# Two-layer attention and expert kernel: stage ends, loads, and layer 0's last normalisation

## The chip, the cores and the metric

The kernel runs on one core of one Trainium2 chip. The metric is the device time of one launch in microseconds (us), lower being better. Engines are named as in the profile: PE (TensorE), DVE (VectorE), ACT (ScalarE), POOL (GpSimd), SP (SyncE, which here only issues DMAs).

## The reference

Two transformer layers over x of 2 x 2048 tokens and 256 channels, 16 heads of 16 channels, in fp32:

```python
xn = _layernorm(x)
x = x + L0_attn(xn) + L0_ffn(xn)      # causal softmax attention with a rank-one bias; 4 experts, top 2
xn = _layernorm(x)
x = x + L1_attn(xn) + L1_ffn(xn)      # causal attention plus a masked second term; 8 experts, top 2, and a shared one
...
def _L0_ffn_ref(h, ...):
    g = softmax(layer_norm(h, rn_g, rn_b) @ router_w.T)
    top2_w, top2_idx = top_k(g, 2); top2_w = top2_w / (sum(top2_w) + 1e-08)
    hid = relu(layer_norm(h @ w1[e], ln_g, ln_b)); expert_out = hid @ w2[e]
    out = sum over the two chosen experts of expert_out * top2_w
    return layer_norm(out, on_g, on_b)
```

The last line of the first expert block is the normalisation with scale `on_g` and bias `on_b` that the change rewrites.

## The kernel before

Five stages follow each other, and each begins when every engine has finished the one before: prep0 (0 to about 177 us), layer 0 (to 1472), mid (to 1666), layer 1 (to 2940) and final. prep0 and mid normalise, project and write q, k and v to DRAM. A layer stage runs attention and the experts together.

**Attention** in a layer stage goes over 8 units u (4 groups of heads x 2 batches). For each unit SP loads QT and KZ (keys and queries of four heads) and V; all three are double buffered by u%2. PE computes `peaks` (L1555, whose row maxima DVE takes at L1380 and L1383), `scores` (L1521), ACT their exponential (L1314) into a ring of 3 quads `probs`, POOL masks the diagonal blocks (`causal`, L1270), and PE sums against V (L1536). In layer 0 a unit's pair is one QT load and four KZ loads; in layer 1 it is 12 loads of 16 partitions by 4 rows of 4 KB (L1072, L1074), and V comes as 4 loads of pieces of 64 bytes (L1085).

**Experts.** The router's softmax and top two (`top_two`, L507) stand at the end of prep0 and of mid. In the layer stage PE counts (L887), DVE turns the counts into slots (`route`, L896 to L929), SP loads the 32 tiles of rows (L1139), POOL scatters each into the slots `xs` by two indirect DMAs (L1283), and the experts read slots. The scatter of layer 1 goes into `xs1`, which `fill_slots` (L545) has zeroed by four DMAs of 2304 KB at layer 0's start. At the end of each layer comes the combine. In layer 0 it is, tile by tile (32 of them): two gathers on POOL (L1293), `mix` on DVE (L1456, L1457), the statistics (L1462 to L1465), `out_rstd` on POOL (L1297), `out_norm` on DVE (L1471), `gain` on POOL (scale L1301, bias L1303, in the one buffer `fo`), and a store by SP (L1229).

**The order.** Every engine of a layer stage works through a fixed list. `Plan` (L729) makes it at build time: each step is put into a lane of its engine with an assumed duration, the steps it comes after, and a time to landing, and `arrange` (L760) picks the step that can start first. A waiting step holds back everything behind it on its engine. SP's pair load is a step of the lane `store_y`, behind the store of the unit's last output. The order is fixed; the waits themselves are semaphores in the emitted code.

## Time and profile before

| | us |
|---|---|
| three runs | 3115.96, 3120.07, 3118.16 |
| median | 3118.16 |
| the profiled execution | 3114.55 |
| its span | 3112.8 |

| engine | busy us | share of span |
|---|---|---|
| PE | 2608.7 | 84% |
| DVE | 2313.7 | 74% |
| ACT | 1575.0 | 51% |
| POOL | 715.4 | 23% |

The mean granted TensorE clock was 0.932 of full speed, and DMA moved 124 GB/s on the mean. A row of the timeline gives start, duration, engine, line, operation, output and inputs, and in square brackets the idle time ahead with what ended it. A queue row (SPq, POOLq) is the time for which the engine was issuing DMAs, not the transfer.

### The profile page before, as it was taken

How to read it: one execution, taken by the hardware profiler on the slowest of the kernel's cores; microseconds unless marked ns; L12 is line 12 of the kernel's file. 1: busy time of each engine (PE TensorE's matmuls, PEld its weight loads, DVE VectorE, ACT ScalarE, POOL GpSimd, SP SyncE). 2: the span in 40 equal slices, each digit the busy share in tenths (PEclk: the TensorE clock that was granted, in tenths of full speed). 3: DMA queues.
4: the chain of work that ended last, by engine and by line, in shares of the span. 5: the costliest groups of instructions: out<-in, count | busy, mean ns of one | idle time of the engine just before them, and what ended most of it. 6: DMA issues, size and time to landing. Idle time of an engine off the chain costs nothing. (4 is left out here: it accounts for less than half of the span.)

```text
span 3112.8 us, 50366 instructions
## 1 busy us (share of the span) xinstructions
PE 2608.7 (84%) x16658; PEld 1268.6 (41%) x16658; DVE 2313.7 (74%) x5700; ACT 1575.0 (51%) x3344; POOL 715.4 (23%) x918
## 2 busy tenths in 40 slices
PE   3626999999999999882782689989999979798699
PEld 2412455444444444310551234434444434342288
DVE  4857888988868688854677688868888858583366
ACT  1413566666666666661331246546665646466411
POOL 3227110101010111576212440000000000005654
PEclk8858999999999999996996899989999989899899
DMA  7575343424342323122877733250527262623664
GB/s 250 201 251 183 106 153 126 123 91 123 106 123 91 121 91 110 57 69 70 275 252 139 160 117 50 33 79 25 94 89 128 89 121 77 114 64 117 178 186 135
DMA packets 447564, 386.28 MB, mean 124 GB/s; under 512 B 155602, under 2 KB 401011, under 8 KB 446291
## 3 DMA queue, kind: packets, MB, share of 16 engines
q1 hardware_dynamic: 434146, 347.61, 41.1%
q0 software_dynamic: 13168, 35.55, 3.5%
q8 instruction: 132, 2.16, 0.3%
q14 instruction: 118, 0.96, 0.1%
HBM read 245.93 MB, written 137.12 MB: 123 GB/s over the span
## 5 line engine op out<-in xcount | busy, mean ns | idle before, releaser
L1314 ACT ACTIVATE layer_probs<-layer_score 128x512 f32<-128x512 f32 (+3 forms) x2560 | 1259.8, 534 | 1025.3 <-PE layer_score L1521 920.0
L1380 DVE TENSOR_REDUCE layer_peaks<-layer_max 128x1 f32<-128x512 f32 x1536 | 968.9, 683 | 116.8 <-PE layer_max L1555 111.6
L1555 PE MATMUL layer_max<-layer_KZ,layer_QT 128*128 128x512 bf16 (+3 forms) x2560 | 804.1, 355 | 147.6 <-DMA layer_KZ<-kp 90.9
L1521 PE MATMUL layer_score<-layer_QT,layer_KZ 128*128 128x512 bf16 (+3 forms) x2560 | 811.5, 353 | 66.1 <-ACT layer_probs L1314 48.1
L1536 PE MATMUL layer_sums<-layer_probs,layer_V 128*32 128x512 f32 (+3 forms) x5120 | 581.6, 547 | 69.8 <-POOL layer_probs L1270 69.8
L1383 DVE CUSTOM_DVE_ANT_0 layer_max<-layer_max,layer_reach 128x128 f32<-128x128 f32 (+3 forms) x1024 | 481.9, 513 | 187.5 <-PE layer_max L1555 183.8
L1555 PEld LDWEIGHTS layer_max<-layer_KZ,layer_QT 128*128 128x128 bf16 x2560 | 231.0, 98 | 621.8 <-DVE layer_peaks L1380 186.8
L1270 POOL TENSOR_SCALAR_AFFINE_SELECT layer_probs<-layer_probs 128x512 f32<-128x512 f32 x256 | 163.8, 641 | 1246.1 <-ACT layer_probs L1314 1245.8
L1521 PEld LDWEIGHTS layer_score<-layer_QT,layer_KZ 128*128 128x128 bf16 x2560 | 241.4, 98 | 464.5 <-ACT layer_probs L1314 295.6
L1536 PEld LDWEIGHTS layer_sums<-layer_probs,layer_V 128*32 128x32 f32 x5120 | 116.9, 109 | 300.2 <-issue 244.5
L1623 PE MATMUL layer_work<-layer_w,layer_hT 128*128 128x256 f32 x536 | 157.8, 384 | 0.2 <-DVE layer_y L1423 0.2
L1275 POOL TENSOR_TENSOR layer_hrstd<-layer_hve,layer_half 128x1 f32<-128x1 f32 x67 | 36.3, 542 | 525.1 <-DVE layer_hve L1432 524.9
L1283 POOL DMA_INDIRECT xs<-layer_row_x,layer_slot_of x128 | 123.4, 964 | 143.1 <-DMA layer_row_x<-xn 110.8
L1383 DVE DVE_READ_ACCUMULATOR2_ANT layer_peaks<- 128x1 f32 x1024 | 143.6, 140 | 0.3
L1293 POOL DMA_INDIRECT layer_pair_y<-ys,layer_slot_of x128 | 123.6, 966 | 70.9 <-issue 24.8
L1605 PE MATMUL layer_work<-layer_w,layer_XT 128*128 128x512 f32 x268 | 139.6, 603 | 0.0
L2172 DVE TENSOR_TENSOR final_at<-final_prod_b,final_causal 128x1024 f32<-128x1024 f32 x64 | 75.4, 1219 | 50.5 <-PE final_prod_b L2255 50.5
L1623 PEld LDWEIGHTS layer_work<-layer_w,layer_hT 128*128 128x128 f32 x536 | 97.7, 191 | 26.5 <-issue 0.9
L1326 ACT ACTIVATE layer_hT<-layer_work,layer_ln 128x128 f32<-128x128 f32 x268 | 101.7, 472 | 5.9 <-PE layer_work L1615 4.1
L1414 DVE COPY layer_sumsT<-layer_sums 128x512 f32<-128x512 f32 x64 | 44.1, 688 | 53.2 <-PE layer_sums L1536 52.2
L2220 ACT COPY final_yT<-final_out_b 128x256 f32<-128x256 f32 x32 | 11.9, 373 | 137.9 <-PE final_out_b L2293 137.9
L1448 DVE SCALAR_TENSOR_TENSOR layer_ff_x<-layer_pair_y,layer_r_coef,layer_ff_x 128x256 f32<-128x256 f32 x32 | 16.0, 500 | 68.9 <-DMA layer_ff_x<-ff 36.9
(284 smaller groups left out, 2816.6 us busy)
## 6 DMA issues: line engine op xcount, KB each, us to landing
layer_w<-in_L_ffn_w SPq DMA_DIRECT2D x134, 512.0 KB, 4.2
layer_QT<-qp SPq DMA_DIRECT2D x48, 256.0 KB, 15.0
layer_KZ<-kp SPq DMA_DIRECT2D x48, 256.0 KB, 16.6
xs<-zeros SPq DMA_DIRECT2D x4, 2304.0 KB, 16.7
layer_eg<-in_L_ffn_experts_gate SPq DMA_DIRECT2D x72, 128.0 KB, 2.1
layer_eu<-in_L_ffn_experts_up SPq DMA_DIRECT2D x72, 128.0 KB, 2.3
layer_ed<-in_L_ffn_experts_down SPq DMA_DIRECT2D x72, 128.0 KB, 2.2
layer_slot_x<-xs SPq DMA_DIRECT2D x18, 512.0 KB, 4.6
```

The lines of the kernel that those rows point to most:

```text
L1270: nc.gpsimd.affine_select(out=edge, in_=edge, compare_op=ALU.is_ge, fill=0.0, base=0, pattern=[[0, 4], [1, P]], channel_multiplier=-1).the ...
L1283: nc.gpsimd.indirect_dma_start(d[f"xs{layer}"], at, row_x[ring][:], None).then_inc(scattered[ring], 16)
L1293: nc.gpsimd.indirect_dma_start(pair_y[t % 2][:, j, :], None, d[f"ys{layer}"], at).then_inc(gathered[t % 2], 16)
L1314: nc.scalar.activation(probs[:, m // 4 % QUADS, j, q0:TOK], score_b[m % SCORE_BANKS][:, q0:TOK], ACT.Exp)\
L1326: last = nc.scalar.activation(hT[n % 2][:, k], src[:, k * P:(k + 1) * P], ACT.Relu, bias=gain[:, 1, k:k + 1], scale=gain[:, 0, k:k + 1])
L1380: nc.vector.tensor_reduce(peaks[:, 4 * t + j, ch:ch + 1], max_b[k % MAX_BANKS][:], AX_X, ALU.max)\
L1383: nc.vector.tensor_tensor_reduce(max_b[k % MAX_BANKS][:, 0:w], max_b[k % MAX_BANKS][:, 0:w], reach[:, TOK - w:TOK], 1.0, MASKED, ALU.add, ...
L1521: nc.tensor.matmul(dst[:, q0:TOK], keys, queries, start=True, stop=True).then_inc(score_full, 1)
L1536: last = nc.tensor.matmul(sums_b[SLOT * j:SLOT * (j + 1), q0:TOK], V[u % 2][:, kt, SLOT * j:SLOT * (j + 1)], probs[:, q % QUADS, j, q0:TOK ...
L1555: nc.tensor.matmul(dst[:, 0:w], queries, keys, start=True, stop=True).then_inc(peak_full, 1)
L1605: last = nc.tensor.matmul(bank(("norm", n))[:], XT[n % 2][:, k], w1[n % WEIGHT_RING][:, k, :], start=k == 0, stop=k == KC - 1)
L1623: last = nc.tensor.matmul(bank(("slot taken", n))[:, 0:C], hT[n % 2][:, k], w2[n % WEIGHT_RING][:, k, :], start=k == 0, stop=k == PARTS - 1)
```

## The change

It does the following.

- `top_two` leaves prep0 and mid and becomes the step `choose` at the head of DVE's list in both layer stages. PE's `route` waits for it. In layer 0 the reciprocal root for it is taken on POOL there too.
- The four DMAs that zero `xs1` become 36 pieces (`fill`, 256 KB each), spread over layer 0's list of SP.
- The pair load gets a lane of its own and waits for the last score matmul of the unit two before. V is a step `values` apart from it.
- In layer 1, V comes as one DMA into `staged` in pieces of 256 bytes, and POOL spreads it (`values`). SP waits for the spread before the next staged load.
- In layer 1, the load of a token group (`group`, XT) waits for a matmul of the experts rather than for a store, in its own lane. Zeroed rows of QT and KZ are dropped: peaks contract 96 rows and scores 98; constants in KZ are set by POOL.
- In layer 0 some waits for memsets at the start of SP's list are narrowed to the loads that need them.
- In layer 0's combine, `gain` is gone. `out_norm` is two SCALAR_TENSOR_TENSOR instructions on DVE (with `on_g` and `on_b` as tensors), into one of two buffers `fo`.

The diff, cut to its core:

```diff
+            put("sp", "values", ("values", (u,)), 0.5, [("values", u - 1)] if u else [], ("staged", u), lands=8.0)
+            put("pool", "values", ("values", (u,)), 2.2, [("staged", u)] + ([("value", q - S.steps() - 1)] if u > 1 else []), ("values", u))
...
-                put("sp", "store_y", ("pair", (u + 2,)), 3.0 if turns == 1 else 8.0, [], ("pair", u + 2), lands=3.0)
+                put("sp", "pair", ("pair", (u + 2,)), 2.5 if turns == 1 else 6.0, [("scores", m - 1)], ("pair", u + 2), lands=8.0)
+            if g == S.GB - 1 and turns == 1 and u + 2 < S.HG * S.B:
+                put("sp", "values", ("values", (u + 2,)), 0.5, [("value", q - 1)], ("values", u + 2), lands=8.0)
...
-    put("pe", "route", ("route", ()), 0.7, [], ("counted",))
+    put("dve", "route", ("choose", ()), 14.0, [], ("picked",))
+    put("pe", "route", ("route", ()), 0.7, [("picked",)], ("counted",))
...
+        if n < S.S1 // 2:
+            put("sp", "fill", ("fill", (n,)), 0.5, [("turn_x", n)], None)
...
-        put("dve", "out_norm", ("out_norm", (t,)), 0.41, [("out_rstd", t)] + done("stored_ff", t - 1), ("normed", t))
-        put("pool", "gain", ("gain", (t,)), 1.5, [("normed", t)], ("gained", t))
-        put("sp", "store_ff", ("store_ff", (t,)), 0.5, [("gained", t)], ("stored_ff", t), lands=2.0)
+        put("dve", "out_norm", ("out_norm", (t,)), 1.2, [("out_rstd", t)] + done("stored_ff", t - 2), ("normed", t))
+        put("sp", "store_ff", ("store_ff", (t,)), 0.5, [("normed", t)], ("stored_ff", t), lands=2.0)
...
-                put("sp", "group", ("group", (c,)), 0.6, done("stored_ff", c - 2), ("group", c), lands=2.5)
+                put("sp", "group", ("group", (c,)), 0.6, [("up", x - S.KC - 1)], ("group", c), lands=4.0)
...
+                    if u == 0:
+                        sp.wait_ge(setup, 1)
+                        apart(sp, tick)
...
-                    for j in range(4):
-                        h = hg * 4 + j
-                        sp.dma_start(V[u % 2][:, :, SLOT * j:SLOT * j + HD],
-                                     d["xn1"][b * T:(b + 1) * T, h * HD:(h + 1) * HD].rearrange("(n p) e -> p n e", p=P))\
-                            .then_inc(v_in[u % 2], 16)
+                    if u:
+                        sp.wait_ge(v_spread, u)
+                        apart(sp, tick)
+                    sp.dma_start(staged[:], d["xn1"][b * T:(b + 1) * T, hg * 4 * HD:(hg + 1) * 4 * HD].rearrange("(n p) e -> p n e", p=P))\
+                        .then_inc(v_staged, 16)
...
-            if stack:
-                sp.wait_ge(setup, 3)
             load_pair(0)
             if stack:
                 for g in range(S.GB):
                     load_rows(0, g)
+                load_values(0)
...
-                sp.wait_ge(ones_set, 6)
-            load_values(0)
-            if not stack:
                 load_group(1)
             load_pair(1)
-            load_values(1)
             if stack:
+                load_values(1)
                 load_shared1(sp, a, keep)
-                fill_slots(sp, d["xs1"], keep["zeros"], filled)
...
                 elif kind == "pair":
                     u, = args
+                    sp.wait_ge(score_full, 4 * NQ * (u - 1))
+                    apart(sp, tick)
                     load_pair(u)
+                elif kind == "values":
+                    u, = args
+                    if stack:
+                        sp.wait_ge(value_done, NQ * (u - 1))
+                        apart(sp, tick)
                     load_values(u)
+                elif kind == "fill":
+                    n, = args
+                    sp.dma_start(d["xs1"][2 * n * P:2 * (n + 1) * P, :].rearrange("(n p) c -> p n c", p=P),
+                                 keep["zeros"][:].unsqueeze(1).broadcast_to([P, 2, C])).then_inc(filled, 16)
...
+            if stack:
+                nc.gpsimd.memset(half[:], -0.5).then_inc(ones_set, 1)
+                pool_e.wait_ge(ones_set, 1)
+                apart(pool_e, tick)
+                pool_e.wait_ge(gate_var, 1)
+                nc.gpsimd.tensor_tensor(row[1][:], row[0][:], half[:], ALU.pow).then_inc(gate_rstd, 1)
+                nc.gpsimd.memset(KZ[1][:], 0.0).then_inc(ones_set, 1)
...
+                if kind == "values":
+                    u, = args
+                    pool_e.wait_ge(v_staged, 16 * (u + 1))
+                    if u > 1:
+                        pool_e.wait_ge(value_done, NQ * (u - 1))
+                    nc.gpsimd.tensor_copy(V[u % 2][:].rearrange("p n (j e) -> p (n j) e", j=4)[:, :, 0:HD],
+                                          staged[:].rearrange("p n (j e) -> p (n j) e", j=4)).then_inc(v_spread, 1)
...
-                elif kind == "gain":
-                    t, = args
-                    pool_e.wait_ge(fo_ready, t + 1)
-                    nc.gpsimd.tensor_tensor(fo[:], fo[:], ong[:, 0], ALU.mult).then_inc(fo_chain, 1)
-                    pool_e.wait_ge(fo_chain, t + 1)
-                    nc.gpsimd.tensor_tensor(fo[:], fo[:], ong[:, 1], ALU.add).then_inc(fo_done, 1)
...
+            act.wait_ge(logits, 1)
+            nc.scalar.activation(big[3], big[2], ACT.Exp).then_inc(gate_exp, 1)
...
+                if kind == "choose":
+                    be = lambda v: v.unsqueeze(1).broadcast_to([P, S.TILES, E])
+                    bt = lambda v: v.unsqueeze(2).broadcast_to([P, S.TILES, E])
+                    if stack:
+                        links.link(nc.vector.tensor_scalar(row[0][:], keep["mv2"][:, :, 1], EPS_LN, None, ALU.add))
+                        dve.sem_inc(gate_var, 1)
+                        links.link(nc.vector.tensor_tensor(big[0], bt(keep["mv2"][:, :, 0]), be(keep["GB"][:, 0:E]), ALU.mult))
+                        links.link(nc.vector.tensor_tensor(big[1], keep["rl0"][:], big[0], ALU.subtract))
+                        dve.wait_ge(gate_rstd, 1)
+                        links.link(nc.vector.tensor_tensor(big[0], big[1], bt(row[1][:]), ALU.mult))
+                        links.link(nc.vector.tensor_tensor(big[1], big[0], be(keep["GB"][:, E:2 * E]), ALU.add))
+                    top_two(nc, dve, links, S.TILES, E, big, row, gate_exp, logits, gate, pick, stack)
+                    if not stack:
+                        links.link(nc.vector.tensor_scalar(coef[:], gate, 0.5, None, ALU.mult))
+                    dve.sem_inc(picked, 1)
...
-                    if t:
-                        dve.wait_ge(ff_stored, 16 * t)
-                    nc.vector.tensor_scalar(fo[:], acc[:, t % GT], omv[:, 0:1], orstd[:, 0:1], ALU.subtract, ALU.mult)\
+                    if t >= 2:
+                        dve.wait_ge(fo_stored[t % 2], 16 * (t // 2))
+                    links.link(nc.vector.scalar_tensor_tensor(fo[t % 2][:], acc[:, t % GT], omv[:, 0:1], ong[:, 0], ALU.subtract, ALU.mult))
+                    nc.vector.scalar_tensor_tensor(fo[t % 2][:], fo[t % 2][:], orstd[:, 0:1], ong[:, 1], ALU.mult, ALU.add)\
...
+                    if m == 4 * NQ * u and u < 2 and not stack:
+                        pe.wait_ge(setup, u + 1)
+                    keys = KZ[u % 2][SHIFTED, j, kt * P:(kt + 1) * P]
+                    queries = QT[u % 2][SHIFTED, 0 if stack else j, g * TOK + q0:(g + 1) * TOK]
...
-                            pe.wait_ge(v_in[u % 2], 16 * (1 if stack else 4) * (u // 2 + 1))
+                        if g == 0 and stack:
+                            pe.wait_ge(v_in[u % 2], 16 * (u // 2 + 1))
+                        elif g == 0:
+                            pe.wait_ge(v_spread, u + 1)
...
+                    queries = QT[u % 2][ROWS, 0 if stack else j, qt:qt + P]
+                    keys = KZ[u % 2][ROWS, j, ch * TOK:ch * TOK + w]
...
+                    pe.wait_ge(picked, 1)
```

The order of instructions shows three places.

**SP at layer 0's start.** xs<-zeros is the fill, layer_row_x<-xn the row tiles that POOL scatters. Before, and then with the change; the third piece is where the first small fills now stand.

```order
40 L848 DMA wg<-in_L_ffn_shared_gate 128x2x256
41 L849 DMA wu<-in_L_ffn_shared_up 128x2x256
42 L850 DMA wd<-in_L_ffn_shared_down 128x2x256
43 L545 DMA xs<-zeros 128x18x256 x4
44 L1139 DMA layer_row_x<-xn 128x256 x4
45 L1201 TENSOR_LOAD layer_expert_of
46 L1201 ISA x2
```

```order
40 L836 DMA wg<-in_L_ffn_shared_gate 128x2x256
41 L837 DMA wu<-in_L_ffn_shared_up 128x2x256
42 L838 DMA wd<-in_L_ffn_shared_down 128x2x256
43 L1151 DMA layer_row_x<-xn 128x256 x4
44 L1213 TENSOR_LOAD layer_expert_of
45 L1213 ISA x2
```

```order
79 L1230 DMA layer_slot_x<-xs 128x256 x5
80 L1138 DMA xs<-zeros 128x2x256
81 L1230 DMA layer_slot_x<-xs 128x256
82 L1138 DMA xs<-zeros 128x2x256
83 L1230 DMA layer_slot_x<-xs 128x256
84 L1138 DMA xs<-zeros 128x2x256
```

The four large fills ahead of the rows are gone, and pieces of 128x2x256 stand between later loads and stores.

**SP and POOL at layer 1's start.** layer_V is V, layer_staged the staged values. SP behind pair 1's loads, before and then with the change:

```order
907 L1074 DMA layer_KZ<-kp 16x4x2048
908 L1085 DMA layer_V<-xn 128x16x16 x4
909 L1139 DMA layer_row_x<-xn 128x256 x4
910 L1151 TENSOR_LOAD layer_expert_of
911 L1151 ISA x2
912 L1152 ISA
```

```order
941 L1080 DMA layer_KZ<-kp 16x4x2048
942 L1092 DMA layer_staged<-xn 128x16x64
943 L1151 DMA layer_row_x<-xn 128x256 x4
944 L1092 DMA layer_staged<-xn 128x16x64
945 L1102 DMA layer_XT<-xnT 128x2x512
946 L1092 DMA layer_staged<-xn 128x16x64
947 L1163 TENSOR_LOAD layer_expert_of
948 L1163 ISA x2
```

POOL's list up to the scatters and first masks, before and then with the change:

```order
320 L1260 MEMSET layer_reach 128x512
321 L1262 AFFINE_SELECT layer_reach<-layer_reach 128x512
322 L1283 DMA xs<-layer_row_x,layer_slot_of 9216x256 x8
323 L1270 AFFINE_SELECT layer_probs<-layer_probs 128x4x128 x4
324 L1283 DMA xs<-layer_row_x,layer_slot_of 9216x256 x28
325 L1270 AFFINE_SELECT layer_probs<-layer_probs 128x4x128 x2
```

```order
244 L1281 MEMSET layer_reach 128x512
245 L1283 AFFINE_SELECT layer_reach<-layer_reach 128x512
246 L1288 MEMSET layer_KZ 2x8192
247 L1297 COPY layer_V<-layer_staged 128x64x16 x2
248 L1317 DMA xs<-layer_row_x,layer_slot_of 9216x256 x10
249 L1304 AFFINE_SELECT layer_probs<-layer_probs 128x4x128
250 L1317 DMA xs<-layer_row_x,layer_slot_of 9216x256 x6
251 L1304 AFFINE_SELECT layer_probs<-layer_probs 128x4x128 x3
```

Before, four row tiles are loaded and scattered ahead of the first mask; with the change two spreads and five tiles are ahead of it, and SP loads the fifth row behind eight experts' fetches.

**DVE in layer 0's combine.** One tile and the start of the next, before and then with the change:

```order
2001 L1471 TENSOR_SCALAR layer_fo<-layer_acc,layer_omv,layer_orstd 128x256
2002 L1456 TENSOR_SCALAR layer_acc<-layer_pair_y,layer_r_coef 128x256
2003 L1457 SCALAR_TENSOR_TENSOR layer_acc<-layer_pair_y,layer_r_coef,layer_acc 128x256
2004 L1462 BN_STATS layer_ostat<-layer_acc 128x6
2005 L1464 BN_AGGR layer_omv<-layer_ostat 128x2
2006 L1465 TENSOR_SCALAR layer_ove<-layer_omv 128x1
2007 L1471 TENSOR_SCALAR layer_fo<-layer_acc,layer_omv,layer_orstd 128x256
```

```order
1942 L1512 SCALAR_TENSOR_TENSOR layer_fo<-layer_acc,layer_omv,ong 128x256
1943 L1513 SCALAR_TENSOR_TENSOR layer_fo<-layer_fo,layer_orstd,ong 128x256
1944 L1497 TENSOR_SCALAR layer_acc<-layer_pair_y,layer_r_coef 128x256
1945 L1498 SCALAR_TENSOR_TENSOR layer_acc<-layer_pair_y,layer_r_coef,layer_acc 128x256
1946 L1503 BN_STATS layer_ostat<-layer_acc 128x6
1947 L1505 BN_AGGR layer_omv<-layer_ostat 128x2
1948 L1506 TENSOR_SCALAR layer_ove<-layer_omv 128x1
1949 L1512 SCALAR_TENSOR_TENSOR layer_fo<-layer_acc,layer_omv,ong 128x256
```

The tile has the same steps in the same order, with two instructions in place of L1471.

## Rows read from the trace of the kernel before

**Rows 1.** Waits of PE in layer 0, 177 to 1472: us in total, times, longest

```profile
PE layer_max L1555 <- DMA layer_KZ<-kT: 33.5, 5, 24.5
```

**Rows 2.** Timeline, end of prep0 and layer 0 start: start, us, engine, line

```profile
162.01 0.97 DVE L409 TENSOR_SCALAR prep_row<-prep_mv 128x32 f32<-128x32 f32 x1
...
169.08 3.21 SPq L227 DMA_DIRECT2D lnT<-ln  x4
...
176.31 0.29 DVE L532 TENSOR_TENSOR gate<-prep_big,prep_row 128x128 f32<-128x128 f32 x1
...
178.03 3.47 DVE L1365 MEMSET layer_KZ<- 128x4096 uint32 x1 [1.42 <-DVE gate L532]
...
191.14 0.50 PE L1555 MATMUL layer_max<-layer_KZ,layer_QT 128*128 128x128 bf16 x3 [24.52 <-DMA layer_KZ<-kT]
...
200.57 0.29 DVE L929 TENSOR_REDUCE layer_r_coef<-layer_r_picked 128x32 f32<-128x128 f32 x1
...
201.17 17.48 SPq L545 DMA_DIRECT2D xs<-zeros  x4
...
232.69 1.12 POOL L1283 DMA_INDIRECT xs<-layer_row_x,layer_slot_of  x1 [46.36 <-DMA layer_row_x<-xn]
...
251.88 1.94 PE L1536 MATMUL layer_sums<-layer_probs,layer_V 128*32 128x512 f32 x8 [33.91 <-POOL layer_probs L1270]
```

**Rows 3.** Window of layer 0: busy time of each engine, clock, DMA share, GB/s

```profile
217.50:251.50 34.00, 0.39 (x2) 0.10 (x1) 1.82 (x4) 0.00 (x0) 12.13 (x13) 0.55 0.92 301
```

**Rows 4.** Timeline of DVE and POOL in layer 0's combine

```profile
1278.38 0.34 DVE L1456 TENSOR_SCALAR layer_acc<-layer_pair_y,layer_r_coef 128x256 f32<-128x256 f32 x1
...
1278.76 0.48 DVE L1457 SCALAR_TENSOR_TENSOR layer_acc<-layer_pair_y,layer_r_coef,layer_acc 128x256 f32<-128x256 f32 x1
...
1405.07 0.72 POOL L1301 TENSOR_TENSOR layer_fo<-layer_fo,ong 128x256 f32<-128x256 f32 x1 [0.53 <-DVE layer_fo L1471]
...
1405.10 0.84 DVE L1456 TENSOR_SCALAR layer_acc<-layer_pair_y,layer_r_coef 128x256 f32<-128x256 f32 x1
...
1405.98 0.90 DVE L1457 SCALAR_TENSOR_TENSOR layer_acc<-layer_pair_y,layer_r_coef,layer_acc 128x256 f32<-128x256 f32 x1
...
1410.60 0.84 DVE L1456 TENSOR_SCALAR layer_acc<-layer_pair_y,layer_r_coef 128x256 f32<-128x256 f32 x1
...
1460.31 0.41 DVE L1471 TENSOR_SCALAR layer_fo<-layer_acc,layer_omv,layer_orstd 128x256 f32<-128x256 f32 x1 [2.62 <-DMA ff<-layer_fo]
```

**Rows 5.** Timeline of SP, POOL and PE at layer 1's start

```profile
1653.15 0.54 SPq L1782 DMA_DIRECT2D kp<-mid_part  x1
...
1707.21 27.07 SPq L1085 DMA_DIRECT2D layer_V<-xn  x4
...
1738.49 1.10 POOL L1283 DMA_INDIRECT xs<-layer_row_x,layer_slot_of  x1 [51.41 <-DMA layer_row_x<-xn]
...
1749.29 1.08 PE L1536 MATMUL layer_sums<-layer_probs,layer_V 128*32 128x512 f32 x4 [19.35 <-POOL layer_probs L1270]
...
1756.74 1.78 SPq L1139 DMA_DIRECT2D layer_row_x<-xn  x4
```

**Rows 6.** Windows of layer 1: pair 0's loads alone; V loads alone

```profile
1667.00:1694.00 27.00, 0.00 (x0) 0.00 (x0) 21.13 (x6) 0.00 (x0) 19.52 (x12) 0.50 1.03 117
...
2086.00:2090.00 4.00, 0.00 (x0) 0.00 (x0) 0.00 (x0) 0.00 (x0) 0.00 (x0) 0.50 1.00 77
```

**Rows 7.** Waits of PE in layer 1, 1666 to 2940

```profile
PE layer_max L1555 <- DMA layer_KZ<-kp: 90.9, 4, 48.4
...
PE layer_work L1640 <- DMA layer_XT<-xnT: 13.5, 1, 13.5
```

**Rows 8.** Timeline of PE and SP around the last pair's load

```profile
2653.41 0.23 PE L1521 MATMUL layer_score<-layer_QT,layer_KZ 128*128 128x128 bf16 x1
...
2658.68 0.33 SPq L1122 DMA_DIRECT2D y<-layer_y  x1
...
2690.12 0.50 PE L1555 MATMUL layer_max<-layer_KZ,layer_QT 128*128 128x128 bf16 x3 [19.30 <-DMA layer_KZ<-kp]
```

More of the change, by code:

```diff
@@ L586, in attention_lanes @@
                     after = [("causal", q)]
+                if kt == g == 0 and (u > 1 or turns > 1):
+                    after.append(("values", u))
                 if kt == 0 and q:
@@ L683, in expert_lanes1 @@
             for i in range(GT):
[L684 removed]
+                put("sp", "fetch", ("fetch", (x, i)), 2.4, [("routed",)] + (done("down", x - 2, 1) if r >= 2 else []),
                     ("fetch", x, i), lands=4.0)
@@ L968, in stage_layer @@
         acc = sb("acc", [P, GT, C])
+        pick = sb("pick", [P, S.TILES, E])
+        if stack:
+            gate, *big = [sb(f"gate{n}", [P, S.TILES, E])[:] for n in range(6)]
+        else:
+            slot_x = [sb(f"slot_x{n}", [P, GT, C]) for n in range(2)]
+            first = [slot_x[0][:, n, :].rearrange("p (n e) -> p n e", e=E) for n in range(GT)]
+            gate, big = first[0], [first[1], keep["rl1"][:], first[2], first[3]]
+        row = [sb(f"row{n}", [P, S.TILES]) for n in range(3)]
         row_x = [sb(f"row_x{n}", [P, C]) for n in range(ROWS_RING)]
@@ L1898, in _ @@
                 split(it)
-            top_two(nc, dve, c, S.TILES, E, big, row, gate_exp, logits, keep["gate1"], keep["pick1"], False)
         @block.scalar
```

157 lines of the change are left out of this document (67 added, 90 removed).

## The prediction

> **What bounds the kernel now.** The busy shares of the page come first: no engine is at its limit over the span, so the waits must be read stage by stage. The chain of waits ends in the final stage and says nothing of the rest. The waits of PE, stretch by stretch, do, because in both layer stages PE is the engine that carries the most work.
>
> Layer 0's start: PE reaches its first value matmul at about 218, when the ring of three quads is full, and gets it at 251.88 [rows 2], after 33.91 us of waiting. The mask it waits for stands on POOL behind the scatters, and POOL waited 46.36 us for the rows. They were queued behind the zero fill, which SP issued from 201.17 on for 17.48 us [rows 2]. In that window PE, DVE and ACT are all but idle and DMA runs at a share of 0.92 and 301 GB/s [rows 3]. Layer 0's middle: PE waits five times for a KZ load, 33.5 us; without the first (24.5, the stage's start) four waits of 9.0 us are left [rows 1]. Layer 0's end: the combine, a loop of DVE and POOL of 5.50 us per tile (1405.10 to 1410.60 [rows 4]), for 32 tiles beside the last attention units and a few after them. Layer 1's start: first value at 1749.29, a 19.35 us wait for POOL again [rows 5]. Layer 1's middle: KZ loads cost PE 90.9 us in four waits, of which 48.4 is the start, so 42.5 is left, and one XT load 13.5 [rows 7]: 56 us.
>
> **1. Layer 0's start.** Two terms. top_two leaves prep0: it ran from 162.01 to 176.60 [rows 2], 14.6 us. SP, the next to end, was done at 172.29, so with the 0.8 us from the last end to the new stage (176.60 to about 177.4) layer 0 starts at 173.1 in place of 176.6: 3.5 us earlier. In it DVE does the 3.47 memset, then the 14.6 of choose, and is ready at about 192. Before, the counting began with the first peak at 191.14 and route ended at 200.86, 9.7 us later [rows 2]; so it now ends at about 202.5, 2 later. Choose is exposed, but it replaces a wait for KZ. Second, the fill: SP now issues the rows behind the weights of the shared expert, so they are there when route ends. POOL issues two scatters per tile, 1.26 us apart, and six tiles precede the first mask: 202.5 + 6 x 2.53 = 217.7; mask and matmul start take about 2: first value at 219.7 against 251.9. **Gain 32.** Bounds: 36, if scatters overlap the missing rows' wait no more than here; 26, if rows still land late (the 36 pieces stand far behind them).
>
> The fill's 9.4 MB moves into layer 0. Taken at 301 GB/s [rows 3], one 256 KB piece is 0.9 us of the queues, and DMA was not PE's limit outside these waits. I take 0, with 36 x 0.9 = 31 the other end if each stood alone ahead of a load that PE waits for.
>
> **2. Layer 0's middle.** The pair load is released by the last score rather than by the unit's last store. The lag between these is 5.3 us for the last unit of layer 1 (2653.41 to 2658.68 [rows 8]). Four waits average 2.2 us, so 5 earlier covers them, unless the new list puts the peaks earlier too: of the list, 14 to 18 score steps now precede them in place of 19 to 22. **Gain 8** of 9, bounds 4 and 12.
>
> **3. Layer 0's combine.** The gain on POOL starts at 1405.07 and mix at 1405.10: both run together, and mix takes 0.84 + 0.90. Where no gain stood beside it, it took 0.34 + 0.48 [rows 4], 0.92 less. The loop is mix, gathers, rstd, norm. The norm grows from 0.41 by two instructions of 0.48 in its place and a link between them, about +0.7. Loop: 5.50 - 0.92 + 0.7 = 5.28; over some 25 tiles 6 us, and 3 for the early tiles. The last four tiles wait 2.62 for the store of the single buffer [rows 4]; with two buffers about 1.2 of it remains per tile: 5. **Gain 13**, halved for nothing; bounds 0 (DVE is then the slower: its work for a tile goes up while attention's needs it too) and 30 (0.92 everywhere plus 2.62 for each of ten tiles).
>
> The Trainium skill (GPSIMD Engine Reference, Specifications) says that POOL and DVE share interfaces to SBUF, with contention for DVE instructions with two SBUF inputs. The new norm consists of just such instructions. By that rule each would be held by a POOL instruction beside it (the gathers' preparation) as mix was; the sum would then lose the 0.84 to 0.90 that mix shows, twice per tile. That is the second rival.
>
> **4. Layer 1's start.** kp's store, issued at 1653.15 [rows 5], needs 5.6 us, so layer 1 starts at about 1659, 7 earlier than 1666. Choose (13 us) hides under the first pair's loads: 3.1 MB at 117 GB/s with nothing else running is 27 us [rows 6]. But a serial chain takes its place. Pair 0 and pair 1 now fill the queue to 1659 + 56 = 1715, the staged values land about 1718, the first spread (1024 elements; L1301 does 256 in 0.72 [rows 4], so at most 2.9, I take 2.2) ends 1721, staged 1 lands 1725, its spread ends 1728, and only then SP gets to eight fetches. In the old trace row 4 came at 1756.74, 22.4 after the V load (1707.21 + 27.07 = 1734.28) [rows 5], 4 of them rows, so the fetches are 18.4: 1746; row 4 lands 1748.5, its scatter takes 2.5, the mask and start 3: first value 1755, 5.5 later than now. PE has done more before it: the list now puts two gates, two ups and eight downs ahead, some 8 us of matmuls. **Gain 2**, bounds -12 (all work there stands in any case) and +15 (7 earlier, no added chain, 8 more done).
>
> The Trainium skill (DMA: Bandwidth & Descriptors, Specifications) asks for at least 512 bytes for line rate, and the staged pieces have 256. By it a staged load would stay near V's pace, some 5 us slower than I take it for each of the two in this chain, and the sum would come out near 3057; this is part of rival (c).
>
> **5. Layer 1's middle.** The 13.5 for XT goes: it stood behind V on SP, and its load now stands ahead of the pair's. KZ's waits stay. From last score to landing are 2690.12 - 2653.41 = 36.7 [rows 8], 5.3 of it the lag; 31.4 remain, and that is the rate of the loads, not V: pair 0's loads alone run at 117 GB/s at a share of 1.03 [rows 6]. What of it PE covers is the work that the list puts between. By the list that falls for unit 6 from 22.7 to 11.6 us and for unit 7 from 13.4 to 10.2 (planner's durations); so I take waits of 2, 19 and 18 us for units 5, 6, 7 (6.0, 17.2, 19.3 now). **Gain 56 - 40 = 16**, bounds 5 and 45.
>
> V itself falls: its 512 KB at 77 GB/s [rows 6] are 6.8 us, in 8192 pieces. Staged is 2048 pieces: 1.7 us if a piece costs the same, 6.8 if a byte does; in this stretch either is queued behind the pair and needed a unit later, so I put it at 0.
>
> **6. The spreads.** Six more copies of POOL at up to 2.9 us, behind a ring of three quads: 0, other end -13 with the mask behind each. Fewer memsets and shorter contractions change no duration that the rows hold: 0.
>
> **Sum.** 32 + 8 + 13 + 2 + 16 = 71. Against the profiled execution's 3114.55 that is 3043.5. The median of the runs is 3118.16, 3.6 above it, so the forecast is **3047**.
>
> **The rivals.**
> (a) The pair loads get faster or wait less without V's small pieces in the queue, and layer 1's waits fall to about 10: 30 more, 3017. For it: SP was blocked by V for 27 us [rows 5]. Against it: rows 6. Chance 0.12.
> (b) The combine gains nothing: norm's two instructions are held by POOL (1.7 per tile, 32 tiles, less the 0.92 gain: some 25 worse than my +13), and the lists in the tail go by DVE: 3072. Chance 0.14.
> (c) The chain of part 4 takes 15 more: the staged loads keep V's pace of 77 GB/s (5 each) and SP, held at its second wait for a spread, issues the fetches 5 later: 3062. Chance 0.1.
> (d) The other side: the spread stands on POOL in front of the first mask of a unit and waits for V's load and the last value of the unit two before; PE waits behind it in every unit. It must cost 77 us over six units, 13 each, to end slower. For it: one mask late on POOL in layer 0 cost PE 34 [rows 2]. Against it: staged is loaded one unit early. At 16 each: 3143. Chance 0.04.
> (e) The change does not do what it says at the start: rows still land late since three weights and both pairs are ahead of them; gain 10 in place of 32: 3069. Chance 0.05.
> The forecast has 0.55.
>
> **How the numbers follow.** Measurements of this kernel can tell about 0.2%, 6 us, from no change. The range reaches from (a) down a little, 3012, to (b) and (e) with their spread, 3080; what is outside is (d) and combinations, under 0.2. Faster 0.94, within 0.2% 0.02, slower 0.04 (rival d).
>
> **What would show it.** The first value matmul of layer 0 at about 220, with no large fill ahead of the rows; route's end near 202. No KZ wait over 1 us in layer 0's middle. Mix at 0.34 + 0.48, a loop of about 5.3, no wait for the store at its end. In layer 1 the first value near 1702 (1755 less 32 + 8 + 13 from before it), pair loads still at about 117 GB/s, no XT wait, KZ waits of 15 to 20 in units 6 and 7. It is wrong if the pair loads run faster, if the loop is 5.5 or more, or if layer 1's first value is over 10 us off.

## The result, and the profile after

| | us |
|---|---|
| before, median of 6 runs | 3116.25 (3109.1 to 3120.07) |
| with the change, median of 6 runs | 3097.42 (3094.73 to 3099.64) |
| ratio | 0.9947, 95% interval 0.9934 to 0.996 |
| profiled execution with the change | 3094.73, span 3093.0, clock 0.931 |

The change is faster, by some 19 us. Forecast were 71, and 3012 to 3080 as the range: the time lies outside it, though on the forecast side of no change. In the tables and below, a span or a stretch is of the profiled execution, a time is the median of the runs. Four marks on PE divide the span: layer 0's first value matmul, mid's first matmul, layer 1's first value matmul and its last one.

| stretch | before | after | difference | forecast |
|---|---|---|---|---|
| to layer 0's first value | 251.9 | 223.4 | -28.5 | -32 |
| from there to mid's first matmul | 1231.8 | 1197.1 | -34.7 | -21 (parts 2 and 3) |
| from there to layer 1's first value | 265.6 | 272.5 | +6.8 | -2 |
| from there to layer 1's last value | 1176.5 | 1213.8 | +37.3 | -16 |
| from there to the end | 187.0 | 186.3 | -0.7 | 0 |

So layer 0 gave 63 us, 10 more than forecast, and layer 1 took 44 of them back. The timeline of the kernel with the change at layer 0's start (start, duration, engine, line):

```profile
194.88 1.89 SPq L1151 DMA_DIRECT2D layer_row_x<-xn  x4
...
201.90 1.12 POOL L1317 DMA_INDIRECT xs<-layer_row_x,layer_slot_of  x1 [10.04 <-DVE layer_r_coef L917]
...
217.84 0.96 POOL L1317 DMA_INDIRECT xs<-layer_row_x,layer_slot_of  x1 [5.93 <-DMA layer_row_x<-xn]
...
223.40 1.94 PE L1582 MATMUL layer_sums<-layer_probs,layer_V 128*32 128x512 f32 x8 [4.70 <-POOL layer_probs L1304]
```

The rows are loaded ahead of route's end, and POOL waits for DVE's routing, not for them [rows 2]. The first value comes 3.7 later than forecast because POOL waits 5.9 once more, for row tile 4, which SP issues behind the first experts' weights. The sum had no such wait, though the kernel before has one of 3.6 at the same tile. PE's wait is 4.70 in place of 33.91.

The waits of PE and of DVE in the same kernel, 1600 to 2925, that is layer 1 (total, times, longest):

```profile
PE layer_max L1598 <- DMA layer_KZ<-kp: 75.8, 3, 41.7
PE layer_max L1598 <- DVE layer_peaks L1421: 34.9, 13, 16.5
PE layer_max L1598 <- DVE layer_peaks L1424: 24.1, 14, 14.3
...
PE layer_sums L1582 <- POOL layer_probs L1304: 18.4, 3, 16.4
...
PE layer_work L1703 <- DVE layer_y L1464: 9.6, 1, 9.6
```

```profile
DVE layer_y L1464 <- DMA y<-layer_y: 85.8, 6, 18.2
```

The KZ waits are what was forecast (75.8 less the first, 41.7, is 34.1; forecast 39), and the XT wait is gone [rows 7]. New are PE's waits for DVE, and behind them DVE's wait for the store of `y`, six times. The timeline of the first of them shows it (a queue row with x2 also holds the time between its two issues; here the first issue alone took 24.84):

```profile
1850.38 0.32 SPq L1078 DMA_DIRECT2D layer_QT<-qp  x1
...
1856.01 0.42 DVE L1464 TENSOR_TENSOR layer_y<-layer_work,layer_inv 128x256 f32<-128x256 f32 x1
...
1856.93 28.27 SPq L1123 DMA_DIRECT2D y<-layer_y  x2
...
1865.95 0.26 DVE L1461 RECIPROCAL layer_inv<-layer_work 128x16 f32<-128x16 f32 x1
1884.37 0.42 DVE L1464 TENSOR_TENSOR layer_y<-layer_work,layer_inv 128x256 f32<-128x256 f32 x1 [18.16 <-DMA y<-layer_y]
...
1885.45 1.21 PE L1598 MATMUL layer_max<-layer_KZ,layer_QT 96*128 96x512 bf16 x2 [16.49 <-DVE layer_peaks L1421]
```

Read it in the order of time. The twelve pair loads are issued first. DVE then writes the unit's last output into `y`, and SP issues its store behind them, and behind a staged load, on the same queue. The next unit's first output is ready 10 us later, but there is one buffer, and the store lands with the pair, 27 us after its issue. From the pair's first issue to this landing are 34 us, of which the pair's 3.1 MB at 117 GB/s [rows 6] make 27, an estimate; how much of the rest is the staged load's no run tells. DVE stands, and peaks stand behind it on DVE. The same place in the timeline of the kernel before:

```profile
1921.57 0.32 SPq L1122 DMA_DIRECT2D y<-layer_y  x1
...
1927.58 26.82 SPq L1085 DMA_DIRECT2D layer_V<-xn  x4
1931.08 0.42 DVE L1423 TENSOR_TENSOR layer_y<-layer_work,layer_inv 128x256 f32<-128x256 f32 x1
1954.52 4.00 SPq L1122 DMA_DIRECT2D y<-layer_y  x2
1957.67 0.42 DVE L1423 TENSOR_TENSOR layer_y<-layer_work,layer_inv 128x256 f32<-128x256 f32 x1 [0.54 <-DMA y<-layer_y]
```

There the unit's last store was issued ahead of the pair, so the buffer was free for the next output 10 us later. The store of that output came late, when SP had issued V's four loads, but the output after it was due only 27 us later, and DVE waited 0.54 (2.2 us in all of layer 1). So a late store of the next unit's first output does no harm, as 27 us follow it; with the change the store before it is late too, and only 10 us follow that one.

A wait of PE costs more than its length. Windows of the kernel with the change around the wait above (time, busy time of PE, its weight loads, DVE, ACT and POOL, granted clock, DMA share, GB/s):

```profile
1860.00:1868.00 8.00, 7.97 (x51) 3.47 (x51) 6.09 (x17) 4.98 (x12) 0.74 (x2) 1.00 1.06 115
...
1877.00:1885.00 8.00, 0.00 (x0) 0.00 (x0) 0.63 (x2) 0.00 (x0) 0.00 (x0) 0.50 0.80 170
1885.00:1890.00 5.00, 4.55 (x17) 1.30 (x18) 3.98 (x7) 1.08 (x2) 0.00 (x0) 0.50 0.07 26
```

The granted clock fell to the lower of its two levels (1.2 of 2.4 GHz) while PE stood, and stayed there for 3.5 to 6 us of work after each of the five waits that PE had behind `y`.

Layer 0's combine in the same kernel: one tile of DVE, and the group of all 32 (ns min/median/max).

```profile
1349.05 0.48 DVE L1512 SCALAR_TENSOR_TENSOR layer_fo<-layer_acc,layer_omv,ong 128x256 f32<-128x256 f32 x1 [2.33 <-POOL layer_orstd L1331]
1349.57 0.48 DVE L1513 SCALAR_TENSOR_TENSOR layer_fo<-layer_fo,layer_orstd,ong 128x256 f32<-128x256 f32 x1
1350.16 0.35 DVE L1497 TENSOR_SCALAR layer_acc<-layer_pair_y,layer_r_coef 128x256 f32<-128x256 f32 x1
1350.55 0.48 DVE L1498 SCALAR_TENSOR_TENSOR layer_acc<-layer_pair_y,layer_r_coef,layer_acc 128x256 f32<-128x256 f32 x1
...
1354.21 0.48 DVE L1512 SCALAR_TENSOR_TENSOR layer_fo<-layer_acc,layer_omv,ong 128x256 f32<-128x256 f32 x1 [2.32 <-POOL layer_orstd L1331]
```

```profile
L1512 DVE SCALAR_TENSOR_TENSOR layer_fo<-layer_acc,layer_omv,ong x32: 467/485/843, 1247.4 to 1401.0; 128x256 f32<-128x256 f32 x32
```

Mix is at 0.35 + 0.48, and the loop is 5.16 (1354.21 - 1349.05). The first norm to the last take 153.5 us, against 181.3 before.

### The profile page after: what moved, and what is told of

Read it like the earlier page. It is cut to its first block and busy times, and to the rows that moved or that the text cites. A ratio compares the mean times of both kernels' runs of the same rounds, so it can differ in the third digit from the quotient of the medians.

```text
span 3093.0 us, 50391 instructions
## 1 busy us (share of the span) xinstructions
PE 2626.9 (85%) x16658; PEld 1271.6 (41%) x16658; DVE 2297.9 (74%) x5728; ACT 1572.0 (51%) x3344; POOL 678.5 (22%) x862
## 5 line engine op out<-in xcount | busy, mean ns | idle before, releaser
L1598 PE MATMUL layer_max<-layer_KZ,layer_QT 96*128 96x512 bf16 (+7 forms) x2560 | 808.2, 356 | 169.6 <-DMA layer_KZ<-kp 75.8
L1565 PE MATMUL layer_score<-layer_QT,layer_KZ 128*128 128x512 bf16 (+7 forms) x2560 | 815.0, 353 | 63.1 <-ACT layer_probs L1344 48.6
L1598 PEld LDWEIGHTS layer_max<-layer_KZ,layer_QT 128*128 128x128 bf16 (+1 forms) x2560 | 231.0, 98 | 650.7 <-DVE layer_peaks L1421 230.0
L1565 PEld LDWEIGHTS layer_score<-layer_QT,layer_KZ 128*128 128x128 bf16 (+1 forms) x2560 | 241.3, 98 | 461.4 <-ACT layer_probs L1344 293.6
L1464 DVE TENSOR_TENSOR layer_y<-layer_work,layer_inv 128x256 f32<-128x256 f32 x64 | 27.2, 424 | 87.8 <-DMA y<-layer_y 85.8
```

The lines of the kernel that those rows point to most:

```text
L1565: nc.tensor.matmul(dst[:, q0:TOK], keys, queries, start=True, stop=True).then_inc(score_full, 1)
L1598: nc.tensor.matmul(dst[:, 0:w], queries, keys, start=True, stop=True).then_inc(peak_full, 1)
```

## The experiments

Each was timed beside the kernel before on the same chip. The ratio is to that kernel.

**1. e1: the pair load behind the store again.** The changed kernel, layer 1 only:

```diff
-                put("sp", "pair", ("pair", (u + 2,)), ...
+                put("sp", "pair" if turns == 1 else "store_y", ("pair", (u + 2,)), ...
```

> The changed kernel, with layer 1's pair load put back into the lane of the y stores, so that the last y store of a unit is issued ahead of the twelve loads. Theory A (the early pair load delays the y store, and DVE waits for the single y buffer): DVE's waits for the y store in layer 1, 85.8 us in six, fall to under 15, PE's idle time in layer 1's middle from some 100 us to 45 to 60, and the kernel takes 3045 to 3065. Theory B (the waits come from the staged values, the group loads or from what SP has in its queue in general): the y waits go but others of the same size take their place, and the time stays within 10 us of 3097.

Measured: 3028.57 us (3025.77 to 3037.32), ratio 0.9693 [0.9669, 0.9717]. That is 69 us under the change's 3097.42, 79 by the two ratios, and 3.1% faster than before; the forecast range was 3045 to 3065. PE's waits in layer 1:

```profile
PE layer_max L1598 <- DMA layer_KZ<-kp: 82.0, 4, 42.0
PE layer_sums L1582 <- POOL layer_probs L1304: 18.4, 2, 17.6
```

Theory A holds, theory B falls: DVE waits for `y` once, 3.0 us, and nothing took the place of the other waits. The three KZ waits behind the start are 7.5, 16.7 and 15.8, 40 us together. The stretch from layer 1's first value to its last takes 1147.6 us, 66.2 less than with the change. Its windows, of the change and of e1:

```profile
1692.90:2906.80 1213.90, 1076.26 (x6774) 468.02 (x6777) 890.46 (x2157) 667.17 (x1372) 197.60 (x248) 0.94 0.37 85
```

```profile
1701.90:2849.70 1147.80, 1069.02 (x6777) 465.92 (x6777) 890.00 (x2157) 667.85 (x1372) 198.50 (x248) 0.96 0.39 90
```

PE's idle time falls by 59 (most of it the 63 of its waits behind `y`, less 6 by which the KZ waits grow), and the busy time of the same matmuls by 7, at a clock of 0.96 in place of 0.94. The forecast for e1 left that second part out.

**2. e2: two buffers for y in layer 1,** the early pair load kept:

```diff
-        y = sb("y", [P, GT, 4, HD])
+        NY = 1 if stack else 2
+        y = [sb(f"y{n}", [P, GT, 4, HD]) for n in range(NY)]
...
-                        dve.wait_ge(y_stored, 16 * (S.GB * u + g))
+                        dve.wait_ge(y_stored[g % NY], 16 * ((S.GB * u + g) // NY))
```

> The changed kernel with two buffers for y in layer 1, the order of issue unchanged. Theory A: the store is late as before (issued behind the pair load), but only the second output after it would wait: DVE's waits for y under 20 us in all, time 3040 to 3060, some us better than with the pair behind the store, as the load also starts earlier. Theory B: SP or the queue is the bound, the wait moves to the second buffer, and the time stays above 3080.

Measured: 3033.47 us (3028.79 to 3039.75), ratio 0.9718 [0.9693, 0.9743]. DVE waits for `y` no more, though one of its stores still took 25.73 us to issue and 28.3 to land; the longest wait of PE behind DVE's peaks is 4.8. So it was the single buffer and the queue together: either remedy removes the loss. The time is 64 us under the change, 71 by the ratios, and under the forecast 3040 to 3060. Forecast to be some us better than e1, it is not: the two intervals overlap.

**3. f1: the early pair load alone, on the kernel before:**

```diff
-                put("sp", "store_y", ("pair", (u + 2,)), 3.0 if turns == 1 else 8.0, [], ("pair", u + 2), lands=3.0)
+                put("sp", "store_y" if turns == 1 else "pair", ("pair", (u + 2,)), 3.0 if turns == 1 else 8.0,
+                    [] if turns == 1 else [("scores", m - 1)], ("pair", u + 2), lands=3.0)
...
+                    if not stack:
+                        sp.wait_ge(score_full, 4 * NQ * (u - 1))
+                        apart(sp, tick)
                     load_pair(u)
+                    if not stack:
+                        sp.wait_ge(value_done, NQ * (u - 1))
+                        apart(sp, tick)
                     load_values(u)
```

> The kernel before with one part of the change alone: layer 1's pair load in its own lane, waiting for the last score matmul, ahead of the y stores (V stays four loads of small pieces behind it). Theory A (the y store queued behind the pair load costs what the change lost): DVE waits 60 to 110 us for y stores in layer 1 and the kernel takes 3150 to 3190, slower than before by 30 to 70. Rival: the load is only earlier, nothing waits for the store, and the time is within 8 us of before or up to 25 faster.

Measured: 3199.66 us (3195.97 to 3211.37), ratio 1.0261 [1.0222, 1.0301]: slower by 79, a little over the forecast 30 to 70. The waits of DVE and of PE, 1670 to 2990:

```profile
DVE layer_y L1430 <- DMA y<-layer_y: 82.4, 5, 22.9
```

```profile
PE layer_max L1562 <- DMA layer_KZ<-kp: 83.0, 3, 48.6
PE layer_max L1562 <- DVE layer_peaks L1390: 29.2, 16, 15.8
PE layer_work L1647 <- DMA layer_XT<-xnT: 28.5, 2, 27.5
...
PE layer_max L1562 <- DVE layer_peaks L1387: 25.4, 14, 21.7
...
PE layer_work L1666 <- DVE layer_y L1430: 14.6, 1, 14.6
```

DVE waits 82.4 us for `y`, against 85.8 with the whole change, and PE behind DVE about as long as there (69.2 in these three rows; 68.6 with the change). To this comes an XT load that now waits 27.5, where it stood behind V's four loads for 13.5 before. f1 isn't the pair alone, though: V's four loads stay behind the pair, ahead of the store, so the store is late because SP reaches it late (no `y` store takes over 5.8 us from issue to landing) and not because it stands behind the pair in the queue. That the pair's place in the queue is enough is shown by e1 and e2, on the kernel with the change.

**4. e3: the norm alone, on the kernel before.** The edit is the change's own for `combine_lanes0`, `gain`, `out_norm` and `fo` (see the diff above).

> The kernel before with one part of the change alone: layer 0's last normalisation as two operations of DVE with scale and bias, gain on POOL gone, two buffers fo. Forecast's part 3: 13 us faster (0 to 30), mix at 0.34 and 0.48, loop 5.3 us per tile, no wait for the store. Rival b: the two new operations are held by POOL, the loop stays at 5.5 or more, and the time is within 3 us of before or slower.

Measured: 3088.16 us (3075.5 to 3089.54), ratio 0.9874 [0.9842, 0.9906]. The medians differ by 35, more than twice the forecast 13; the profiled executions differ by 26 (spans 3086.8 and 3112.8). Mid's first matmul starts at 1453.67 against 1483.67, 30.0 earlier. The timeline of its first tiles shows what the sum missed (POOL's row is the preparation of a gather):

```profile
1283.84 0.48 DVE L1467 SCALAR_TENSOR_TENSOR layer_fo<-layer_acc,layer_omv,ong 128x256 f32<-128x256 f32 x1
1284.12 1.07 POOL L1295 DMA_INDIRECT layer_pair_y<-ys,layer_slot_of  x1 [0.32 <-DVE layer_acc L1453]
1284.36 0.49 DVE L1468 SCALAR_TENSOR_TENSOR layer_fo<-layer_fo,layer_orstd,ong 128x256 f32<-128x256 f32 x1
...
1287.10 0.48 DVE L1467 SCALAR_TENSOR_TENSOR layer_fo<-layer_acc,layer_omv,ong 128x256 f32<-128x256 f32 x1
```

Here a tile takes 3.26 us. The first six norms are 2.66, 3.26, 3.25, 3.25 and 5.91 apart, against 6.61, 7.06, 8.22, 7.38 and 6.41 before: 17 us in five tiles, of which the next three give back 6 (24.4 against 18.8). What bound these tiles before was POOL, busy for 31.30 of 36 us in this window of the kernel before:

```profile
1283.00:1319.00 36.00, 28.34 (x164) 7.99 (x156) 29.65 (x71) 21.83 (x50) 31.30 (x39) 1.00 0.26 81
```

**5. g3 and g4: which half of the norm.** g3 is the kernel before with two buffers `fo` and gain on POOL; g4 has scale and bias on DVE with one buffer.

```diff
 g3
-                    nc.vector.tensor_scalar(fo[:], acc[:, t % GT], ...
+                    nc.vector.tensor_scalar(fo[t % 2][:], acc[:, t % GT], ...
...
 g4 (from e3)
-                    if t >= 2:
-                        dve.wait_ge(fo_stored[t % 2], 16 * (t // 2))
+                    if t:
+                        dve.wait_ge(ff_stored, 16 * t)
```

> The kernel before with two buffers fo alone, gain still on POOL. It splits the 30 us that the norm alone gave (e3). By the forecast's sum the buffers are worth the 11.9 us of DVE's waits for the store at most: 5 to 12 us faster, mix still 0.84 and 0.90. Rival: the waits for the single buffer also hold the early tiles, and it gives 20 or more.

> The kernel before with scale and bias on DVE but one buffer fo. If POOL's time is what held the early tiles (gain, two gathers and the root on POOL, some 6.6 us a tile), this alone gives 15 to 25 us and the last tiles still wait for the store, some 3.2 to 3.6 us a tile. Rival: without the second buffer every tile waits for the store and it gives under 8.

Measured: g3 3113.19 us (3108.72 to 3120.66), ratio 0.9986 [0.9972, 1.0]; g4 3091.14 us (3087.44 to 3095.63), ratio 0.991 [0.9881, 0.9939]. The tile rows of the norm, of g3 and of g4:

```profile
L1475 DVE TENSOR_SCALAR layer_fo<-layer_acc,layer_omv,layer_orstd x32: 404/412/1295, 1286.7 to 1458.0; 128x256 f32<-128x256 f32 x32
```

```profile
L1463 DVE SCALAR_TENSOR_TENSOR layer_fo<-layer_acc,layer_omv,ong x32: 469/485/1423, 1282.6 to 1441.9; 128x256 f32<-128x256 f32 x32
```

From the first norm to the last it is 181.3 before, 171.3 in g3, 159.3 in g4, 154.5 with both (e3). Taking gain off POOL is worth 22 of the 27 us, the second buffer 10 alone and 5 on top. In time g3 shows only 4, within 0 to 9, so under its forecast in the median; g4 shows 26, within 19 to 37, a little over its forecast of 15 to 25.

**6. e4: the fill alone, on the kernel before:**

```diff
+        if n < S.S1 // 2:
+            put("sp", "fill", ("fill", (n,)), 0.5, [("turn_x", n)], None)
...
-                fill_slots(sp, d["xs1"], keep["zeros"], filled)
```

> The kernel before with the zero fill of layer 1's slots alone in 36 pieces through layer 0. Forecast's part 1: first value matmul at 218 to 224 in place of 251.9, 28 to 34 us faster in all, so 3082 to 3090. Rival: the rows land late all the same or the pieces are paid for later in layer 0, and the gain in the time is under 15.

Measured: 3099.55 us (3088.84 to 3102.62), ratio 0.9926 [0.9903, 0.995]: 16 to 30 us by the ratio, 23 by the medians, so under the forecast and touching it. Timeline and window of e4 (its profiled execution was the fastest of its four):

```profile
223.85 1.93 PE L1541 MATMUL layer_sums<-layer_probs,layer_V 128*32 128x512 f32 x8 [6.29 <-POOL layer_probs L1275]
```

```profile
600.00:625.00 25.00, 24.70 (x145) 11.81 (x143) 21.14 (x53) 17.11 (x38) 2.36 (x4) 1.00 0.32 98
```

The first value is 28.0 earlier. With pieces of the fill in between, PE is as busy in this window as before (24.70 and 24.81 of 25 us, at 98 and 86 GB/s), and the stretch from the first value to mid takes 1230.1 against 1231.8.

**7. f2 and g2: layer 1's start.** In f2 (on e1) pair 1's loads go behind row tile 7; in g2 (on g1, below) they go two at a time between row tiles 5 to 15.

```diff
 f2
+                    if n == 7 and not stack:
+                        load_pair(1)
...
 g2
+                    if not stack and n % 2 == 1 and 5 <= n <= 15:
+                        load_pair(1, [(n - 5) // 2])
```

> The kernel with the pair load behind the store (e1), and in layer 1's start pair 1's twelve loads behind row tile 7 in place of ahead of the first staged load. Theory A (the staged load and the rows wait behind pair 1's transfer of some 28 us): first value matmul 20 to 30 us earlier after the stage's start than in e1, and 12 to 28 us off the time, about 3000 to 3016. Rival: the fetches and scatters bound the start, the first value moves by under 8 us, and the time by under 8.

> As g1, with pair 1's twelve loads two at a time between row tiles 5 to 15. In f2 the row tiles behind pair 1 waited for it and PE waited 16 us there in place of at the first value; spread out, no row waits for more than two pair loads. If the queue behind pair 1 is what the start costs: first value 15 us earlier after the stage's start and no wait over 6 us after it, time 12 to 25 us under g1. Rival: the fetches, 18 us of SP's time, and the scatters bound it: under 5 us.

Measured: f2 3026.92 us (3022.68 to 3029.44), ratio 0.9695 [0.9662, 0.9727], no gain that can be told from e1; g2 3015.97 us (3010.72 to 3021.11), ratio 0.9666 [0.9636, 0.9695]. The timeline of f2, of POOL and PE:

```profile
1676.06 0.65 POOL L1306 TENSOR_SCALAR_AFFINE_SELECT layer_probs<-layer_probs 128x512 f32<-128x512 f32 x1
...
1728.00 1.93 PE L1584 MATMUL layer_sums<-layer_probs,layer_V 128*32 128x512 f32 x8 [15.88 <-POOL layer_probs L1306]
```

From the stage's first load to the first value f2 takes 80.6 us, e1 96.6: 16 earlier, under the forecast 20 to 30. But the row tiles behind pair 1 waited for it, and PE's wait of 16 us moved to 1728. In g2 the wait is nearly gone (PE's waits, 1600 to 2850), and the first value comes 17.6 earlier than in g1 (77.5 for 95.1):

```profile
PE layer_sums L1591 <- POOL layer_probs L1313: 6.9, 4, 5.7
```

So the pair's transfer in front of the rows was the larger part of the start's cost, as part 4 of the forecast had it. Of the 17.7 us that g1 waits for masks, 10.8 went, and the time fell by 14, as forecast for g2.

**8. f3 and g1: the order of the pair loads.**

```diff
-                    for n, (q_part, k_part) in enumerate(PRODUCTS):
+                    for n, m in ((0, 5), (1, 4), (4, 1), (5, 0), (2, 3), (3, 2)):
+                        q_part, k_part = PRODUCTS[n][0], PRODUCTS[m][1]
```

QT takes slot n and KZ slot m, on e1 (f3) and on e2 (g1).

> As e1, with the order of the twelve pair loads changed so that neighbouring transfers go to different groups of partitions. If the rate (112 to 117 GB/s at a DMA share of 1) is set by the few partitions that one transfer writes, transfers in flight together now spread: the pair takes 15 to 22 us in place of 28, the three KZ waits (40 us in e1) fall under 20, time 2995 to 3015. Rival: one transfer is served at a time or the pieces themselves set the rate; no change within 6 us of e1.

> Two y buffers with the early pair load (e2) and the order of the pair loads of f3. If f3's 4 us shorter pair transfer is real, each KZ wait in layer 1 is 3 to 5 us shorter than in e2 and the time 8 to 14 us under e2: 3018 to 3026. If f3's difference was the spread of runs, no change within 4 us of e2.

Measured: f3 3025.18 us (3019.85 to 3029.91), ratio 0.9695 [0.966, 0.973]; g1 3029.77 us (3025.12 to 3034.61), ratio 0.9712 [0.9683, 0.9742]. Neither can be told from its base. In f3's profile the three KZ waits are 7.1, 10.9 and 14.8 (e1: 7.5, 16.7, 15.8), in g1's two of 16.3 (e2: 16.6, 17.6). Inconclusive; a shorter transfer isn't shown.

**9. f4: small pieces again.** As e1, the staged load as four DMAs of 64-byte pieces:

```diff
+                    for j in range(4):
+                        h = hg * 4 + j
+                        sp.dma_start(staged[:, :, HD * j:HD * (j + 1)], ...
```

> As e1, with each staged load as four DMAs of pieces of 64 bytes (8192 packets) in place of one of 256-byte pieces. If small pieces cost nothing behind the pair (forecast, part 5), only the start gets later: 5 to 12 us slower than e1. Rival a (V's small pieces fill the queue and hold SP and the loads): SP held for some 25 us at each, KZ and other waits 20 us or more longer, 3050 or more.

Measured: 3046.52 us (3045.38 to 3047.64), ratio 0.976 [0.9729, 0.9791]: 18 us over e1, so between the forecast 5 to 12 and the rival. From the first peak of layer 1 to its first value, f4 takes 76.8 (1626.06 to 1702.86) and e1 66.1 (1635.75 to 1701.87), 10.7 less; the other 7 lie between the first value and the last. The timeline of POOL in f4:

```profile
1662.04 1.04 POOL L1300 COPY layer_V<-layer_staged 128x1024 f32<-128x1024 f32 x1 [44.89 <-DMA layer_staged<-xn]
1670.74 1.04 POOL L1300 COPY layer_V<-layer_staged 128x1024 f32<-128x1024 f32 x1 [7.67 <-DMA layer_staged<-xn]
```

POOL waits 7.67 for the second staged load, with the change 4.37. Rival (a) of the forecast is not borne out: the KZ waits are 42.8 against 40, and behind the start SP is held by a staged load for over 6 us only once (27.12).

## Why the prediction was wrong

**The step that failed** is part 5's gain of 16 for layer 1's middle. Its account of the moved pair load had the release (5.3 us earlier, in part 2 and here) and the work between, and never asked what the load was moved past; the wait for the `y` buffer was put at nothing without a reason. On SP's list the pair passed the unit's last y store. That store then lands with the pair, and DVE waits for the one buffer: 85.8 us of DVE, which cost PE 63 (16.5, 9.6, 16.0, 14.3 and 6.6; the sixth wait of DVE fell together with PE's last for KZ), and the lower clock after them some 7 more (e1). In place of a gain of 16 the stretch lost 37. e1 and e2 remove the wait in two different ways and give 69 and 64 us (79 and 71 by the ratios); f1, where the store stands behind the pair and V, costs the kernel before 79. Rival (d) had an end on the slower side, but at the wrong place, the spreads of V. Without that wait the time would have been under the forecast 3047 and within the range: e1 takes 3028.6. That too would have been in part luck, as parts 3 and 5 were put too low.

By the parts:

- **Part 1, 32:** 28.5 in the profile and some 23 (16 to 30) in time alone. Right, off by one row tile that POOL waits for. The pieces of the fill cost nothing that shows.
- **Part 2, 8:** of the 34.7 between the first value and mid, the norm gives some 28 (181.3 to 153.5), which leaves 7. Right: no KZ wait of PE is left in layer 0 behind the start. The 7 is a remainder; no run had this part alone.
- **Part 3, 13:** the mechanism was right, the size was not: 30 in e3. Of the 26.8 us by which e3's norms are done sooner (181.3 to 154.5), the first eight steps from tile to tile give 11.7, where the sum had 3: there POOL was the bound, with two gathers, the root and gain. The next 18 give 10.2 for the 6 in the sum, a steady one 5.16 for the forecast 5.28, and the last five give 4.9 for 5. In g4 taking gain off POOL alone gives 22.
- **Rival (b)** falls. The new norm's instructions take 0.485 us in the median. In the steady loop POOL stands idle while they run; in the early tiles they also run beside the gathers' preparation and take as long (0.49 at 1284.36 in e3, beside POOL's row of 1284.12). What slows them is a mask of POOL: with the change, the five that take 0.84 all run beside one. The Trainium skill (GPSIMD Engine Reference, Specifications) has contention for DVE instructions with two SBUF inputs; the trace agrees for POOL's elementwise instructions: the second instruction of mix fell from 0.90 to 0.48 when POOL's two operations beside it went. For the gathers' preparation, which the prediction took in under the rule, it shows no such loss (0.47 to 0.49 beside it and alone).
- **Part 4, 2:** the first value came 94 us after POOL's first instruction of the stage, against the 96 worked out. The chain was right, with its pieces of other sizes: SP waited for the queue 35.7 at the rows, but a spread takes 1.04, not 2.2. That is 12 more than before, of which the earlier end of mid gives back 5 (7 in the sum), so the first value came 6.8 later, counted from mid's first matmul, against the forecast 5.5. What failed is the credit of 8 for work done ahead: PE was busy 34.1 us before the first value in place of 21.8, but from the first value to the last its busy time is 1069.0 in e1 and 1069.7 before, so the credit can't be found there.
- **Small pieces.** The Trainium skill (DMA: Bandwidth & Descriptors, Specifications) asks for at least 512 bytes for line rate. Staged 1, in pieces of 256 bytes, issued at 1662.07 with little ahead of it, was there 4.3 later, against the 4 of the sum (1721 to 1725); the 5 us more that the prediction worked out for rival (c) didn't come. With pieces of 64 bytes the second load takes 3.3 longer (f4), and the kernel 18 us, more than the 5 to 12 given. Whether 512 bytes would be faster than 256 no run here shows.
- **Part 5, the waits for KZ:** 2, 19 and 18 forecast; 7.5, 16.7 and 15.8 in e1, 40 for 39. The XT wait went. Right but for the store. In e1 the stretch is 28.9 shorter than before, for 16: the sum left out that PE's waits for masks fall from 7.3 to 0.8 us, and some 6 of small waits aren't split. Rival (a) falls with these waits, rival (e) with part 1.

The corrected sum: 28.5 + 7 + 28 - 7 for the start of layer 1 is 56.5. Layer 1's middle would give 29 as in e1 and loses 66 to the y waits, -37. That is 19.5, near the 19.8 of the spans, as it must be, since it adds up the measured stretches.

## What to carry to other kernels

When a large transfer is moved to an earlier place on a queue, list what it now stands ahead of. Here a small store behind it was late by the whole transfer (27.3 us), and as its buffer was single, the engine that fills it was stopped: give such a store two buffers or issue it first. Compare the delay with the time to the next output: 27 us fitted into one gap of the unit (27) and not into the one before it (10). When an engine is relieved (gain off POOL), read its busy share in every stretch of the stage, not only in the steady loop: the part of the gain that the sum missed lay mostly where POOL was the bound.

The best version tried is g2: 3015.97 us, ratio 0.9666, with the change, two y buffers in layer 1, the other order of the pair loads, and pair 1's loads spread between the rows.

## What the runs showed that was not expected

- The issue of a single y store, 0.33 us in the median, took up to 25.03 us behind a pair's and a staged load, so SP stood too. The tile view of `y` of the kernel with the change (ns min/median/max):

```profile
L1123 SPq DMA_DIRECT2D y<-layer_y x32: 319/332/25029, 1710.4 to 2910.1; - x32
...
DMA to landing us min/median/max: 1.8/2.1/27.7
```

- A POOL copy of 128x1024 fp32, spread into pieces of 16, takes 1.04 us, while a TENSOR_TENSOR on 128x256 takes 0.72 [rows 4]. The sum took 2.2.
- Sending neighbouring loads to other groups of partitions (f3, g1) changed no time that these runs can tell; whether the rate of 117 GB/s [rows 6] comes from the 16 partitions of one load stays open.
